# V projection moved from the projection stage into the attention's opening; attention parts staged in DRAM

### What does this kernel compute?

```python
def causal(x):                      # _L0_attn_ref, shortened; _L1_attn_ref has the same core
    q = (x @ Wq).reshape(b, t, 16, 16) * scale
    k = (x @ Wk).reshape(b, t, 16, 16) * scale
    v = (x @ Wv).reshape(b, t, 16, 16)
    dot = jnp.einsum('bqhd,bkhd->bhqk', q, k)
    dot = jnp.where(causal[None, None], dot, -jnp.inf)
    attn = jax.nn.softmax(dot, axis=-1)
    return jnp.einsum('bhqk,bkhd->bqhd', attn, v).reshape(b, t, 256) @ Wo

x = _layernorm(x + _L0_attn_ref(x, ...))      # causal attention 1
x = _layernorm(x + _L0_ffn_ref(x, ...))       # quantised linear layer
x = _layernorm(x + _L1_attn_ref(x, ...))      # causal attention 2
x = _layernorm(x + _L1_ffn_ref(x, ...))       # local attention and feed-forward, twice
```

### What was edited?

V's matmuls leave `project` and are spread over the opening of `attend`, eight blocks of 256 tokens in the four PSUM banks of the scores, and ScalarE alone copies them to `values`. The quantisation of the linear layer's weight moves to the middle of the query and key blocks. The bf16 parts are written to a scratch tensor in DRAM (one transfer for each part of a group), and the stacks are loaded from there: one transfer brings a product's rows of all four heads for the keys, and one for each chunk for the queries, so 30 for a stack in the first attention and 18 in the second. The first attention's V weight is loaded into the tile that later holds the second's.

```diff
@@ -131,7 +136,7 @@
 
 
     TURN_LAG, LEAD, OUTPUT_LAG, LOADED_AFTER = 2, 3, 4, 2
-    STEP_COST, BURST, LOAD_LENGTH = 300, 6500, 160
+    STEP_COST, BURST, LOAD_LENGTH = 300, 6500, 640
 
...
@@ -210,9 +215,8 @@
             g = self.items[n][0]
             if g == 0 or len(what) != 3:
                 return -1
-            asked = (what[0][-1] + 1) * STACK_DMAS
             return self.LOADED_AFTER + next(s for s in range(self.group_start[g - 1], len(self.steps))
-                                            if self.loads_to(s) >= asked)
+                                            if self.loads_to(s) >= STACK_DMAS)
 
         loaded = [stack_at(slot) for slot in slots]
 
...
+    k["parts_dram"] = nc.dram_tensor("parts_dram", (NG, PARTS, P, T), BF16, kind="Internal").ap()
+    k["sent"] = [nc.alloc_semaphore(f"parts_sent_{g}") for g in range(NG)]
...
+    jobs = [("x", i) for i in range(NX)] + qk
     if not rot:
         jobs += [("w", i) for i in range(KT)]
 
     turns = [(what, u - lag) for u in range(NQ + len(order)) for what, lag in order if 0 <= u - lag < NQ]
-    turns.append(("values", 0))
+    if not rot:
+        turns.insert(turns.index(("split", NQ // 2)), ("weights", 0))
...
+                    sp.dma_start(k["wv1"][:, :, :], a["L0_attn_Wv"].rearrange("(t p) n -> p t n", p=P))\
+                        .then_inc(S["wv_in"], 16)
...
                 else:
                     for c in range(NCH):
                         own = slice(c * CH, (c + 1) * CH)
                         sp.dma_start(tab[:, :, own], a["c_rope"].rearrange("t p n -> p t n")[:, :, own])\
                             .then_inc(S[f"rope{c}"], 16)
                 for i, part in enumerate(("high", "mid", "low")):
-                    sp.wait_ge(S[part], NCH)
-                    for j in range(GH):
-                        load_stack(sp, parts, stacks, first, 0, j, S["stacked"], OF_PART[i])
+                    sp.wait_ge(S[part], blocks_to[0])
+                    send_parts(sp, k, parts, first, 0, i, S[f"sent_{part}"])
+                    if i:
+                        done = ("high", "mid")[i - 1]
+                        sp.wait_ge(S[f"sent_{done}"], 16)
+                        load_stack(sp, k, stacks, first, 0, S["stacked"], OF_PART[i - 1])
+                sp.wait_ge(S["sent_low"], 16)
+                load_stack(sp, k, stacks, first, 0, S["stacked"], OF_PART[2])
+                for g in range(1, NG):
+                    for i, part in enumerate(("high", "mid", "low")):
+                        sp.wait_ge(S[part], blocks_to[g])
+                        send_parts(sp, k, parts, first, g, i, k["sent"][g])
                 sp.wait_ge(S["ones"], 2)
-                sp.wait_ge(S["stacked"], 16 * GH * STACK_DMAS)
+                sp.wait_ge(S["stacked"], 16 * stack_loads(first))
 
...
                         for t in range(KT):
                             ins = pe.transpose(ps[:, n % 8, t * P:(t + 1) * P],
                                                Q[0][:, t * C + at * P:t * C + (at + 1) * P], identf[:, :])
-                    elif kind == "v":
-                        for i in range(2):
-                            tok = (2 * at + i) * P
-                            for t in range(KT):
-                                ins = pe.matmul(ps[:, n % 8, i * C:(i + 1) * C], xT[:, t, tok:tok + P], wv[:, t, :],
-                                                start=(t == 0), stop=(t == KT - 1))
                     else:
                         u, r = at // per, at % per
                         g, c = blocks[u]
...
                     return copy(xT[:, n % KT, (n // KT) * CH:(n // KT + 1) * CH], ps[:, n % 8, :])
-                if kind == "w":
-                    return copy(k["wq_lin"][:, v, :], ps[:, n % 8, 0:C])
-                for t in range(2):
-                    own = k["valid"][:, 2 * v + t:2 * v + t + 1]
-                    dst = values[:, 2 * v + t, :, 0:D]
-                    src = ps[:, n % 8, t * C:(t + 1) * C].rearrange("p (h d) -> p h d", h=H)
-                    ins = scaled(dst, src, own)
-                return ins
+                return copy(k["wq_lin"][:, v, :], ps[:, n % 8, 0:C])
 
             @block.scalar
             def _(act):
-                def scaled(dst, src, factor):
...
                 empty("x")
                 for what, u in turns:
-                    if what == "values":
-                        if not rot:
-                            act.wait_ge(S["wlin"], 16 * (KT + 3))
-                            act.activation(small[0][:, :], dl[:, :], ACT.Tanh, scale=4.0).then_inc(S["tan"], 1)
-                            act.activation(da[:, :], da[:, :], ACT.Tanh, scale=4.0).then_inc(S["tan"], 1)
-                            act.wait_ge(S["tan"], 2)
-                            act.activation(dl[:, :], small[0][:, :], ACT.Exp, scale=0.5 * float(np.log(2.0)))\
-                                .then_inc(S["tan"], 1)
-                            act.activation(k["act_factor"][:, :], da[:, :], ACT.Exp, scale=0.5 * float(np.log(2.0)))\
-                                .then_inc(S["tan"], 1)
-                            act.wait_ge(S["valid_in"], 16)
-                        empty("v")
-                        empty("w")
+                    if what == "weights":
+                        act.wait_ge(S["wlin"], 16 * (KT + 3))
+                        act.activation(small[0][:, :], dl[:, :], ACT.Tanh, scale=4.0).then_inc(S["tan"], 1)
+                        act.activation(da[:, :], da[:, :], ACT.Tanh, scale=4.0).then_inc(S["tan"], 1)
+                        act.wait_ge(S["tan"], 2)
+                        act.activation(dl[:, :], small[0][:, :], ACT.Exp, scale=0.5 * float(np.log(2.0)))\
+                            .then_inc(S["tan"], 1)
+                        act.activation(k["act_factor"][:, :], da[:, :], ACT.Exp, scale=0.5 * float(np.log(2.0)))\
...
                 if not rot:
                     dve.wait_ge(S["tables"], 2)
                 for what, u in turns:
-                    if what == "values":
-                        if not rot:
-                            dve.wait_ge(S["wlin"], 16 * (KT + 3))
-                            dve.tensor_copy(k["identb"][:, :], identf[:, :]).then_inc(S["masks"], 1)
-                            dve.tensor_copy(k["mask_qk"][:, :], masks[:, :]).then_inc(S["masks"], 1)
-                            dve.wait_ge(S["tan"], 4)
-                            quantise(dve, S["chain"], wl[:, :, :].rearrange("p t (n e) -> p (t n) e", e=BLK), KT * NB,
-                                     Q, small, dl[:, :].rearrange("p (n o) -> p n o", o=1), None)
-                            dve.wait_ge(S["valid_in"], 16)
-                        empty("v")
-                        empty("w")
+                    if what == "weights":
+                        dve.wait_ge(S["wlin"], 16 * (KT + 3))
+                        dve.tensor_copy(k["identb"][:, :], identf[:, :]).then_inc(S["masks"], 1)
+                        dve.tensor_copy(k["mask_qk"][:, :], masks[:, :]).then_inc(S["masks"], 1)
+                        dve.wait_ge(S["tan"], 4)
+                        quantise(dve, S["chain"], wl[:, :, :].rearrange("p t (n e) -> p (t n) e", e=BLK), KT * NB, Q,
+                                 small, dl[:, :].rearrange("p (n o) -> p n o", o=1), None)
...
 
                     since = s - plan.loaded[g]
                     if since == 1 and g < NG - 1:
-                        for j in range(GH):
-                            sp.wait_ge(S[f"stack{g + 1}_{j}"], 16 * STACK_DMAS)
+                        sp.wait_ge(S[f"stack{g + 1}"], 16 * stack_loads(plan.first_chunk))
                     if g == 0 and since == 1:
+                        for other in range(2, NG):
+                            sp.wait_ge(k["sent"][other], sent_to(layer, other))
...
-                        load_stack(sp, parts, stacks[(g + 1) % 2], plan.first_chunk, g + 1, j, S[f"stack{g + 1}_{j}"],
-                                   (d % STACK_DMAS,))
+                    if 0 in loads:
+                        sp.wait_ge(k["sent"][g + 1], sent_to(layer, g + 1))
+                    if loads:
+                        load_stack(sp, k, stacks[(g + 1) % 2], plan.first_chunk, g + 1, S[f"stack{g + 1}"], loads)
                     rows_after(s)
                     if plan.first_chunk:
...
@@ -918,8 +917,24 @@
                                         skip_group_check=True)
                     ins.then_inc(S["pv_done"], 1)
 
-                for m in plan.steps_slots(-1):
+                def project_values(v):
+
+                    if v >= SCORE_BANKS:
+                        pe.wait_ge(S["v_out"], v - SCORE_BANKS + 1)
+                    for i in range(2):
+                        tok = (2 * v + i) * P
+                        for t in range(KT):
+                            ins = pe.matmul(ps[:, SCORE + v % SCORE_BANKS, i * C:(i + 1) * C], xT[:, t, tok:tok + P],
```

(101 more changed lines are left out.)

4 lines of the change are left out of this document (removed).

### Where does the old version spend its time?

The page is one execution under the profiler, slowest core; times in us unless marked ns, Lnnn a source line. Parts: engine busy times, 40 slices in busy tenths (PEclk is TensorE's granted clock), DMA queues, the critical chain, the costliest instruction groups (busy, mean ns, idle before and its releaser), DMA issues. The chain is left out here.

```text
span 1237.3 us, 20335 instructions; the slowest of 8 cores (1231.4 to 1237.3 us)
## 1 busy us (share of the span) xinstructions
PE 1126.6 (91%) x6510; PEld 514.6 (42%) x6510; DVE 888.4 (72%) x2093; ACT 700.1 (57%) x1618; POOL 228.1 (18%) x247
## 2 busy tenths in 40 slices
PE   6989999999999999876989998999996898979987
PEld 3622333333333334565442232343233455745556
DVE  2599999889988778677569996798514675337733
ACT  3515677767777787533442576767883555226631
POOL 3401000001100001221650000020012441224311
PEclk9959999999999999987996998999998899989999
DMA  4504101400410000200331333122004100020000
GB/s 117 92 12 79 26 1 27 79 3 2 78 27 1 2 1 2 103 7 0 89 67 20 52 106 57 23 43 53 2 1 125 47 2 20 3 73 1 14 9 22
DMA packets 47882, 45.94 MB, mean 37 GB/s; under 512 B 20296, under 2 KB 39324, under 8 KB 47772
## 3 DMA queue, kind: packets, MB, share of 16 engines
q1 hardware_dynamic: 47778, 44.65, 16.5%
HBM read 20.24 MB, written 0.66 MB: 17 GB/s over the span
## 5 line engine op out<-in xcount | busy, mean ns | idle before, releaser
L971 ACT ACTIVATE probs<-banks 128x512 f32<-128x512 f32 (+3 forms) x1088 | 476.5, 519 | 241.8 <-PE banks L939 238.9
L1026 DVE TENSOR_REDUCE chunk_max<-banks 128x1 f32<-128x512 f32 (+1 forms) x720 | 444.2, 667 | 62.8 <-PE banks L897 52.2
L897 PE MATMUL banks<-stack_k,stack_q 96*128 96x512 bf16 (+1 forms) x992 | 353.9, 376 | 19.1 <-DVE chunk_max L1026 6.6
L939 PE MATMUL banks<-stack_q,stack_k 99*128 99x512 bf16 (+3 forms) x1088 | 314.0, 342 | 1.4 <-DMA stack_q<-max_rows 0.9
L916 PE MATMUL banks<-probs,values 128*17 128x512 f32 (+3 forms) x2176 | 240.9, 515 | 0.9 <-ACT o_dims L962 0.4
L897 PEld LDWEIGHTS banks<-stack_k,stack_q 96*128 96x128 bf16 x992 | 97.4, 99 | 230.0 <-DVE chunk_max L1026 135.7
L848 POOL TENSOR_SCALAR_AFFINE_SELECT probs<-probs 128x512 f32<-128x512 f32 x88 | 58.6, 665 | 643.6 <-ACT probs L971 643.2
L939 PEld LDWEIGHTS banks<-stack_q,stack_k 99*128 99x128 bf16 x1088 | 104.2, 99 | 151.1 <-ACT probs L971 74.5
L1022 DVE CUSTOM_DVE_ANT_0 masked_scores<-banks,wide_mask 128x384 f32<-128x384 f32 x192 | 112.9, 616 | 12.3 <-PE banks L897 11.1
L916 PEld LDWEIGHTS banks<-probs,values 128*17 128x17 f32 x2176 | 36.3, 95 | 86.3 <-ACT probs L971 68.6
L1828 ACT ACTIVATE probs_l<-probs_l,nmax 128x256 f32<-128x256 f32 x80 | 40.1, 505 | 50.2 <-DVE nmax L1952 50.2
(11 more groups left out here) (227 smaller groups left out, 1274.9 us busy)
## 6 DMA issues: line engine op xcount, KB each, us to landing
stack_q<-parts SPq DMA_DIRECT2D x96, 64.0 KB, 2.4
stack_k<-parts SPq DMA_DIRECT2D x96, 64.0 KB, 2.4
stack_k<-parts_then_weights SPq DMA_DIRECT2D x96, 64.0 KB, 2.3
stack_q<-parts_then_weights SPq DMA_DIRECT2D x96, 32.0 KB, 2.0
w<-in_L_ffn_w SPq DMA_DIRECT2D x8, 320.0 KB, 3.3
x_tok<-in_L_attn_x SPq DMA_DIRECT2D x4, 512.0 KB, 7.7
rope<-in_c_rope SPq DMA_DIRECT2D x4, 512.0 KB, 7.1
parts_then_weights<-in_L_ffn_wqkv SPq DMA_DIRECT2D x3, 512.0 KB, 12.0
```

The source lines that it names most:

```text
L897: ins = pe.matmul(own, sq[0:MAX_ROW, c, j, i * P:(i + 1) * P], sk[0:MAX_ROW, j, cc * CH:cc * CH + width], start=True, stop=not masked, ski ...
L939: pe.matmul(ps[:, SCORE + q % SCORE_BANKS, off:CH], sk[0:ROWS, j, kt * P:(kt + 1) * P], sq[0:ROWS, c, j, off:CH], start=True, stop=True, s ...
L971: act.activation(probs[:, s % PROBS, j, off:CH], ps[:, SCORE + q % SCORE_BANKS, off:CH], ACT.Exp)\
L1026: dve.tensor_reduce(most, bank[:, 0:len(heads) * width].rearrange("p (h n) -> p h n", n=width), AX.X, ALU.max).then_inc(S["bank_read"], 1)
```

### What were the times without the change?

| | before |
|---|---|
| median of 3 runs | 1244.29 us |
| profiled execution: time, span of the slowest core | 1238.6 us, 1237.3 us |
| PE busy | 1126.6 us (91%) |
| DVE busy | 888.4 us (72%) |
| ACT busy | 700.1 us (57%) |
| POOL busy | 228.1 us (18%) |
| DMA | 45.94 MB in 47,882 packets |
| first attention: first instruction of VectorE in `attend`, first exponential | 61.64 us, 78.18 us |
| second attention: the same two | 643.55 us, 666.86 us |

### What was predicted before the run?

It took VectorE's maxima to limit the openings and a nearly full TensorE to bound the later part. Openings even, 1244.3 - 6 (group changes) - 1 = 1237 us, range 1226 to 1253.

### Faster or slower?

Run time went up by 2.3%.

The changed kernel took 1275.05 us (median of 4 runs) against 1247.85 us for the kernel before beside it: ratio 1.0231, 95% interval 1.0139 to 1.0322, some 29 us. Each of these two medians still counts one run in which the cores of a die showed a lower clock and took longer (1370.81 and 1302.72 us), while the ratios in this document leave such runs out. On a second chip the ratio was 1.0321 (1.0217 to 1.0425). It is slower; the forecast was 1237 us.

A forecast was written before the change was run, and what follows sets the result against it.

The forecast's parts named there:

- The projections end 5 and 4 us earlier: Ends of both attentions' projections: without V, the first ends near 56 us, 5 us earlier; the second near 639.5, 4 earlier.
- V in the opening meets a clock at half speed, and its cost is nonetheless paid for, so that openings come out even within 4 us: Both attention openings: V's 14 us come back partly at half speed, offset by earlier starts; each even within 4 us.
- Idle time and lost clock, about 9 us, not paid again: Before and in each opening: about 9 us of TensorE idle time and lost clock saved, set against 14 us more work.
- 18 transfers for 48 remove the waits at the group changes, 6 us gained: Second attention's group changes: fewer stack transfers remove most of TensorE's stack_k waits, 3.63 and 1.86 us; 6 us with the clock.
- The writes to DRAM pass beside other work: Writes of the parts to DRAM, 6 MB a layer: they pass beside other work.
- The strongest way to slower, V holding both openings 8 us each, 1258 us: Both openings: V's 28 us at half clock delay the stacks' maxima, 8 us each, 1258 us; slower overall given 0.11.

### Why was the prediction wrong?

The main cause of the slowdown is that the change hands a stack of four heads over as a whole. The steps of the second attention grew from 256.9 to 279.4 us, 22.5 of some 32 us. Before, a head's first pass could run once that head's 12 transfers were in. The changed plan gives no head a slot until all four are in, so VectorE starved (2.59 of 20 us busy ahead of a group) and then was the limit (19.93 of 20). That schedule alone, put into the kernel before, made it 14.6 us slower and those steps 13.6 us longer. Of the other 8.9 us, most is waits for stacks that land late: PE waited 8.3 us for the keys' stacks at three group changes, and 0.8 us with the schedule alone. Loading them twice as early only changed part of one loss for the other: the steps took 270.5 us, with 14.8 us of waits, and the timed runs show no gain. With the stacks read from the same DRAM tensor but head by head, the steps took 249.1 us, less than before the change.

The second cause is V in the openings: each grew by 9 us, while the projections gave back 3.0 and 4.6 us. V's move alone made the kernel before 16.4 us slower.

The steps of the prediction, one by one:

- **The projections end 5 and 4 us earlier.** Right in kind: 3.0 and 4.6 us. In the first, on core 2, the other engines had finished by 52 us and the stage waited for its stacks until 57. Their last transfers, issued by 47.3 us, took 9.5 us (median) to land beside the writes, with the DMA engines full (share 1.05 from 54 to 58 us). With V moved and the stacks still loaded from tile to tile, the stage ended no later, 3.1 us earlier than before.
- **V in the opening meets a clock at half speed, and its cost is nonetheless paid for, so that openings come out even within 4 us.** Wrong in both halves. The clock was 0.50 in PE's idle time, 0.62 in the 4 us in which V's matmuls began, and 1.00 after that: full speed, 2.4 GHz, for nearly all of V. The Trainium skill says as much in "TensorE: Matmul & The Clock Gate", Part 1: throttled is the default state, and activity releases it. The trace of the opening with V agrees; in the second opening of the kernel before, the clock stayed low (0.56 on average) though PE was busy 20.16 of 23.31 us. The full clock removes the reason that was given for a slow opening, but the opening was slow all the same. The prediction saw that VectorE's maxima are the limit there, and then counted TensorE's work alone. The first pass has three PSUM banks. When a block of V begins, VectorE has about 1.4 us of scores left in them, the block takes 1.9 us on PE, and the next scores come after it. So VectorE waited for scores seven times in the second opening, 7.1 us in all, where it had been busy 23.07 of 23.31 us before. The load of the exponential's table, 1.28 us, also moved from idle time to just ahead of the first exponential.
- **Idle time and lost clock, about 9 us, not paid again.** Wrong. The clock did come back while V ran, and each opening still grew by 9 us: VectorE's maxima had paced it before, and now VectorE and TensorE waited for each other. Once V was done the clock fell again (0.50 from 86 to 98 us). A sum of one engine's work is no forecast of a stretch that another engine paces.
- **18 transfers for 48 remove the waits at the group changes, 6 us gained.** Wrong in sign, and the step that missed the most. It counted transfers and left aside when the first head may start. The diff showed it: the condition in `stack_at` went from one head's transfers to the stack's, and four semaphores became one. The waits rose from 5.5 to 8.3 us, and the steps by 22.5 us. What the waits and the clock after them cost had been sized about right: with 48 transfers from DRAM, head by head, the waits fell to 0.5 us and the steps by 7.8 us. The count was the same there; what the trace shows to be smaller is the issue of each transfer, 0.42 us against 0.59 to 0.63, and of all 48, 25.7 us against 35.2.
- **The writes to DRAM pass beside other work.** Right in the later stages, where no row shows a cost; in the first projection they share full DMA engines with the loads.
- **The strongest way to slower, V holding both openings 8 us each, 1258 us.** It came true in size (9.2 and 9.3 us) by luck, as the mechanism was another, and it was only part of what came. Twice 8 us on 1244.3 make 1260, and either time lies outside the stated range, which ended at 1253 us. The way to slower that mattered most, the later start of a group's first head, was not named.

The rule that speaks for wide transfers is in the Trainium skill, "DMA: Bandwidth & Descriptors", Bandwidth: batch to 1 MiB or more, as transfers under 64 KB are bound by descriptors. Here the measurement decides otherwise: in the second attention transfers of 64 and 32 KB from DRAM landed in 2.1 and 1.9 us and left 0.5 us of waits, and those of 256 KB took 4.6 us in the changed kernel and 7.7 us where they were loaded twice as early.

Why the loads of four heads take so much DMA time for each byte is not settled; no run changed their shape alone. So it is open, too, how the late landings divide between that shape and the hand-over as a whole. A kernel that loads head by head from DRAM with its writes issued ahead of the loads, which might keep the 7.8 us, was not tried.

### What carries over to other kernels?

Fewer, wider transfers move the moment at which the first consumer may start to the last transfer: look for what the first of them released, in semaphores and in any plan that schedules by it, before counting issues saved. Work put into another engine's "free" time must fit between two refills of the buffers that the limiting engine drains; here, with three banks that VectorE empties in 0.63 us each, a block of 1.9 us did not. When a change both moves and merges, price the order in which things become ready, not the sum of busy time.

### What did the runs show of the hardware?

- Transfers of four heads at once, DRAM to SBUF, filled the DMA engines: from 755 to 770 us of the kernel with the earlier loads, the share was 1.01, 1.12 and 1.05 at 136, 128 and 112 GB/s, which is 107 to 135 GB/s for a full share. The same stack head by head took shares of 0.31 and 0.36 at 85 and 93 GB/s, which is 274 and 258 (85 / 0.31, 93 / 0.36). From tile to tile, before the change, it was 0.43 at 73 GB/s, or 170.
- One transfer of a stack took SyncE 0.59 to 0.63 us to issue from tile to tile and 0.42 us from DRAM in the second attention. Before the change SyncE issued the third group's 48 transfers nearly back to back, from 746.55 to 781.78 us, while each landed in 2.0 to 2.3 us (medians): the issue, and not the landing, paced the loads.
- TensorE's granted clock was back at 1.00 in the window after the one in which matmuls resumed (0.50, 0.62, 1.00 in slices of 4 us). Before the change it stayed at 0.50 from 66 to 94 us, a stretch in which PE was busy 3.02 to 4.00 of every 4 us and VectorE 3.63 to 4.00.
- Two neighbouring cores showed a granted clock of 0.81, neither half nor full, while others had 1.00: cores 6 and 7 from 110 to 170 us in the kernel with the wide loads and V in its old place. Their steps of the first attention took 436 us against 428 to 430 on the other cores.
